# A vision-transformer tower on one core: both attention stages written out for all 64 pairs of images instead of loops of six pairs

## The chip, the core and the metric

One core of one Trainium2 chip runs the whole tower in one launch. The metric is device time in microseconds, from the median of three runs: 3527.46 us (3524.26 to 3533.41). One further execution was profiled; its time, 3519.67 us, belongs to the trace that is read here.

## What is computed

The input is 128 images of 2 x 104 x 104. The tower turns each into 169 tokens of 128 features, adds a first attention and then a second attention followed by a mixture of eight experts. The reference, cut to its steps:

```python
h = tok(x)                            # shifted copies, normalise, gamma/beta, 8x8 convolution
h = h + lsh_attention(layernorm(h))   # 8 heads of 16; queries serve as keys too
h = h + ffn(layernorm(h))             # attention, layer norm, gate, one expert of 8 per token

# lsh_attention, per image and head, 169 x 169:
scores = q @ q.T / sqrt(128)
same   = (bucket_i == bucket_j)       # buckets: 5 signs of q projected on hyperplanes
att    = softmax(scores * (30 + same))
out    = att @ v

# ffn:
o   = softmax(q @ k.T / 4) @ v @ Wo + bo
t   = layernorm(x + o) * g + b
e   = argmax(t @ gate_W + gate_b)     # the expert of each token
out = (gelu(t @ W1[e] + b1[e]) @ W2[e] + b2[e]) * max(softmax(...))
```

## The kernel before, in words

The tokens of all images stay on the chip, in `hT`. Four stages follow one another: `patch_tokens` (until about 310 us of the profile), `lsh_attention` (the first attention, to about 1690 us), `ffn_attention` (the second attention, the gate and the scatter of the rows to their experts, to about 2990 us) and `experts`.

Both attention stages work on pairs of images, 64 in all. Each of the five engines (PE, ACT, DVE, POOL, and SP, which issues most of the DMAs) has a program of its own, and a function `step(s)` that issues its share of the work around pair `s.i`. The stage is a software pipeline: in one step an engine works on several pairs, four ahead to three behind in the first stage (`LEAD, LAG = 4, 3`) and four ahead to six behind in the second. The engines meet through semaphores alone, which only count up, so a wait is for a count that depends on the pair.

`steps()` (line 383) calls `step` for all pairs on an engine. The first steps are written out: 4 steps of lead and then 6 (first stage) or 8 (second stage). Then comes a loop that runs on the engine itself (`eng.Fori`, line 389), whose body is six steps, `Step.UNROLL`, written out after one another. It turns 9 times in the first stage (54 pairs) and 8 times in the second (48 pairs). The last steps and the lag are written out again. Within a loop the number of the pair is a register: a wait for a count goes against a value that register arithmetic works out just before it, and an address such as `hT` at a pair is computed from the register too. In a written-out step both are constants.

`Step` (line 353) hides that difference: `s.i` is the pair (a number or a register expression), `number` a number that is right up to a multiple of six, from which buffers are chosen, and `it` the turn of the loop, or None in a written-out step. Some functions ask for `s.it is None` and then wait for a few more semaphores than in the loop; `has(d)`, which says whether pair `i + d` exists, is always true in the loop.

Lines that the prediction speaks of: on PE `scores` of the first stage (L580 and L585, the first matmuls of a step there), `buckets` (L596, L598), `numerators` (L685) and, in the second stage, `scores` (L1180, L1185), `keys` (L1308, L1310) and `tokens` (L1299, L1300, the last of a step); on ACT `same` (L752), which frees the tile that `buckets` writes; on DVE `products` (L829, one for each image, two in a pair) and `row_max` (L1448, four in a pair). L389 is the loop's own: its counter and its branch. L1655 is the loop of the experts stage, in a function `tiles` of its own.

Of the kernel before, what the change touches and what calls it, by code (L numbers as in the profile page):

```python
# [382 lines left out]
def steps(eng, lead, lag, loop0, step):  # L383


    count = (PAIRS - lead - loop0) // Step.UNROLL
    for i in range(-lead, loop0):
        step(Step(i, i))
    with eng.Fori(0, count) as it:  # L389
        for k in range(Step.UNROLL):  # L390
            step(Step(it * Step.UNROLL + (loop0 + k), loop0 + k, it))
    for i in range(loop0 + count * Step.UNROLL, PAIRS + lag):
        step(Step(i, i))

# [8 lines left out]
def lsh_attention(nc, hT, ident, a, drams):  # L403
# [10 lines left out]
    with ExitStack() as ctx:  # L414
# [68 lines left out]
        with nc.Block() as block:  # L483
            @block.sync
            def _(sp):
# [23 lines left out]
                def step(s):  # L509
# [53 lines left out]
                    if s.has(1):  # L563
                        store_max(s, 1)
                steps(sp, LEAD, LAG, LOOP0, step)


            @block.tensor
            def _(pe):
# [118 lines left out]
                def step(s):  # L688
# [35 lines left out]
                    if s.has(1):  # L724
                        maxima(s, 1)
                steps(pe, LEAD, LAG, LOOP0, step)


            @block.scalar
            def _(act):  # L730
# [52 lines left out]
                def step(s):  # L783
# [31 lines left out]
                    if s.has(2):  # L815
                        same(s, 2, 0, 2)
                        same(s, 2, 0, 3)
                steps(act, LEAD, LAG, LOOP0, step)


# [1190 lines left out]
```

## Time and profile before

| what | value |
|---|---|
| median of three runs | 3527.46 us |
| the profiled execution, its own time | 3519.67 us |
| its span, first to last instruction | 3517.5 us |
| mean granted TensorE clock | 0.883 |
| PE matmuls busy | 3066.6 us, 87% of the span |
| DVE busy | 2054.7 us, 58% |
| POOL busy | 1702.9 us, 48% |
| ACT busy | 1692.3 us, 48% |
| instructions | 98959 |

Between the profiled time and the span lie 2.2 us. The engines' shares are means over four stages. TensorE runs at one of two clocks, 2.4 or 1.2 GHz, and the profile gives the granted share: 1.00 is the first, 0.50 the second, a value between them a mixture over the stretch.

### The profile page before, as it was taken

How to read it: one execution, taken by the hardware profiler on the slowest of the kernel's cores; microseconds unless marked ns; L12 is line 12 of the kernel's file. 1: busy time of each engine (PE TensorE's matmuls, PEld its weight loads, DVE VectorE, ACT ScalarE, POOL GpSimd, SP SyncE). 2: the span in 40 equal slices, each digit the busy share in tenths (PEclk: the TensorE clock that was granted, in tenths of full speed). 3: DMA queues.
4: the chain of work that ended last, by engine and by line, in shares of the span. 5: the costliest groups of instructions: out<-in, count | busy, mean ns of one | idle time of the engine just before them, and what ended most of it. 6: DMA issues, size and time to landing. Idle time of an engine off the chain costs nothing. (4 is left out here: it accounts for less than half of the span.)

```text
span 3517.5 us, 98959 instructions
## 1 busy us (share of the span) xinstructions
PE 3066.6 (87%) x33498; PEld 1923.8 (55%) x33499; DVE 2054.7 (58%) x3997; ACT 1692.3 (48%) x2899; POOL 1702.9 (48%) x2918
## 2 busy tenths in 40 slices
PE   4996998988988988989489999999999998388887
PEld 2442554544544544545256666666666665277776
DVE  8994565665655655656245555555555554355554
ACT  3332565665655655656145544445444553144443
POOL 4773565555655555556223444444444445333333
PEclk8995787888887887888589999999999998699999
DMA  5311343444443433434201222122121223255554
GB/s 232 121 61 38 115 119 117 126 121 118 132 116 108 131 117 111 125 117 129 59 23 50 65 63 62 59 65 62 61 60 61 65 65 100 96 180 178 178 178 146
DMA packets 227278, 363.09 MB, mean 103 GB/s; under 512 B 66480, under 2 KB 132144, under 8 KB 225712
## 3 DMA queue, kind: packets, MB, share of 16 engines
q1 hardware_dynamic: 210480, 308.29, 29.2%
q0 software_dynamic: 15232, 37.98, 3.0%
q10 hardware_dynamic: 1152, 11.08, 0.8%
q8 instruction: 288, 4.72, 0.6%
q14 instruction: 126, 1.03, 0.1%
HBM read 299.40 MB, written 46.57 MB: 98 GB/s over the span
## 5 line engine op out<-in xcount | busy, mean ns | idle before, releaser
L931 POOL TENSOR_TENSOR lsh_scr<-lsh_scr,lsh_nmb 128x507 f32<-128x507 f32 x512 | 586.8, 1179 | 293.9 <-DMA lsh_nmb<-maxima 284.5
L1448 DVE TENSOR_REDUCE att_nmx<-att_s 128x6 f32<-128x1014 f32 x256 | 311.3, 1216 | 335.3 <-PE att_s L1185 334.7
L752 ACT ACTIVATE lsh_fac<-lsh_f,lsh_col 128x507 bf16<-128x507 f32 x512 | 350.4, 684 | 197.1 <-PE lsh_f L598 187.6
L829 DVE SCALAR_TENSOR_TENSOR lsh_scr<-lsh_fac,lsh_s 128x2028 f32<-128x2028 bf16 x128 | 290.2, 2267 | 207.2 <-PE lsh_s L585 207.2
L1354 ACT ACTIVATE att_prob<-att_s 128x1014 f32<-128x1014 f32 x256 | 260.4, 1017 | 202.6 <-PE att_s L1185 201.2
L1623 POOL DMA_INDIRECT t_sorted<-att_rows,att_dest x192 | 192.2, 1001 | 288.7 <-DVE att_dest L1551 246.0
L1780 POOL DMA_INDIRECT out<-moe_ys,moe_ids x176 | 170.3, 968 | 296.7 <-DVE moe_ys L1880 290.1
L837 DVE TENSOR_REDUCE lsh_nm<-lsh_scr 128x12 f32<-128x2028 f32 x128 | 289.0, 2258 | 0.2
L736 ACT ACTIVATE lsh_scr<-lsh_scr 128x1014 f32<-128x1014 f32 x256 | 266.1, 1040 | 35.3 <-POOL lsh_scr L931 21.7
L596 PE MATMUL lsh_f<-lsh_bits 32*128 32x169 bf16 x1024 | 176.2, 255 | 84.2 <-ACT lsh_fac L752 84.2
L217 PE MATMUL tok_pst<-tok_xg,tok_w 128*128 128x384 f32 (+1 forms) x520 | 203.3, 536 | 51.4 <-DMA tok_w<-in_wtok 29.3
L1180 PE MATMUL att_s<-att_kp,att_qp 32*128 32x169 f32 x2048 | 221.8, 335 | 24.9 <-issue 19.0
L1817 PE MATMUL moe_y<-hT,moe_hid 128*128 x1408 | 203.4, 288 | 44.2 <-issue 40.1
L596 PEld LDWEIGHTS lsh_f<-lsh_bits 32*128 32x128 bf16 x1024 | 57.5, 94 | 303.4 <-issue 159.8
L1180 PE MATMUL att_s<-att_qp,att_kp 32*128 32x169 f32 x2048 | 220.4, 333 | 0.2 <-DVE att_nmx L1448 0.2
L1817 PEld LDWEIGHTS moe_y<-hT,moe_hid 128*128 128x128 f32 x1408 | 171.0, 191 | 81.4 <-issue 79.8
L1808 PE MATMUL moe_h<-moe_xt,moe_w 128*128 128x128 f32 x1408 | 196.8, 284 | 7.9 <-DVE moe_pre L1867 5.7
L1600 POOL TENSOR_TENSOR att_nwt<-att_rstd 128x16 f32<-128x16 f32 x213 | 46.3, 217 | 323.8 <-DVE att_rstd L1481 312.7
L1867 DVE TENSOR_TENSOR moe_pre<-moe_h,hT 128x512 f32<-128x512 f32 x176 | 121.7, 692 | 138.0 <-PE moe_h L1808 137.0
L1180 PEld LDWEIGHTS att_s<-att_kp,att_qp 32*128 32x128 f32 x2048 | 154.6, 188 | 67.4 <-issue 60.3
L1808 PEld LDWEIGHTS moe_h<-moe_xt,moe_w 128*128 128x128 f32 x1408 | 173.1, 194 | 20.9 <-issue 15.7
L217 PEld LDWEIGHTS tok_pst<-tok_xg,tok_w 128*128 128x128 f32 x520 | 95.1, 193 | 158.4 <-issue 61.5
(259 smaller groups left out, 7088.5 us busy)
## 6 DMA issues: line engine op xcount, KB each, us to landing
lsh_nmb<-maxima SPq DMA_DIRECT2D x128, 676.0 KB, 4.6
moe_w<-in_w SPq DMA_DIRECT2D x176, 256.0 KB
lsh_nmb<-maxima SPq DMA_DIRECT2D x256, 169.0 KB, 5.2
moe_xs<-t_sorted SPq DMA_DIRECT2D x176, 129.0 KB
att_rb<-reciprocals SPq DMA_DIRECT2D x64, 338.0 KB
tok_blk<-in_xblk SPq DMA_DIRECT2D x14, 896.0 KB, 4.5
hT<-in_ximg ACTq DMA_DIRECT2D x8, 1352.0 KB, 9.9
tok_pat<-in_xpatch SPq DMA_DIRECT2D x13, 832.0 KB, 6.2
```

The lines of the kernel that those rows point to most:

```text
L217: last = nc.tensor.matmul(acc, w_sb[:, s, :], xg[g % NX][:, s, 0:m * IMG], start=s == 0, stop=s == SRC - 1)
L596: mm(ps_f[:, g * T:(g + 1) * T], b[at, g, im, 0:128], b[at, g, im, 0:T], start=True, stop=True)
L736: fn(p[:, 2 * x:2 * x + 2, :], p[:, 2 * x:2 * x + 2, :], ACT.Exp, scale=scale).then_inc(sem("exp"), 1)
L752: fn(fac[im][:, j, :], ps_f[:, 0:3 * T], ACT.Relu, bias=col[:, 3:4], scale=2.0).then_inc(sem("fe"), 1)
L829: nc.vector.scalar_tensor_tensor(scr[s.mod(1, 2)][im][:], fac[im][:], 30.0, ps_s[:, :, 0:3 * T], ALU.add, ALU.mult).then_inc(sem("stt"), 1)
L837: nc.vector.tensor_reduce(nm[im][:, :, 0:4].rearrange("p x j -> p j x"), scr[s.mod(1, 2)][im][:, :, :].rearrange("p j (x t) -> p j x t", t ...
L931: nc.gpsimd.tensor_tensor(v, v, nmb[im][:, :, j, :], ALU.add).then_inc(sem("sub"), 1)
L1180: mm(ps_s[:, j, g * T:(g + 1) * T], w[at, g, im, 0:128], x[at, g, im, 0:T], start=True, stop=True)
L1354: fn(prob[im][:, j:j + 2, :], ps_s[:, j:j + 2, 0:3 * T], ACT.Exp, scale=scale).then_inc(sem("exp"), 1)
L1448: nc.vector.tensor_reduce(nmx[im][:, :, 32 * j + D:32 * j + D + 33:32].rearrange("p x j -> p j x"), ps_s[:, j:j + 2, 0:3 * T].rearrange("p ...
L1808: last = nc.tensor.matmul(ps_h[p][:, f * 128:(f + 1) * 128], w1[k][:, f * 128:(f + 1) * 128], xt[p][:], start=True, stop=True)
L1817: last = nc.tensor.matmul(ps_y[p][:, 0:E], hid[p][:, f, :], w2_sb[:, bass.ds(e * (FC * E) + f * E, E)], start=f == 0, stop=f == FC - 1)
```

## The change

`steps()` no longer makes a loop on the engines. The same 54 and 48 pairs are written out, by a loop of the program that builds the kernel. The turn is given as 0, not None, so that `has` stays true and the additional waits of written-out steps are not made; the pair's number is now a constant, and with it every count that is waited for and every address. `tiles`, the loop of the experts stage, stays a loop.

```diff
@@ -386,9 +386,8 @@
     count = (PAIRS - lead - loop0) // Step.UNROLL
     for i in range(-lead, loop0):
         step(Step(i, i))
-    with eng.Fori(0, count) as it:
-        for k in range(Step.UNROLL):
-            step(Step(it * Step.UNROLL + (loop0 + k), loop0 + k, it))
+    for i in range(loop0, loop0 + count * Step.UNROLL):
+        step(Step(i, i, 0))
     for i in range(loop0 + count * Step.UNROLL, PAIRS + lag):
         step(Step(i, i))
```

Every line below moves up by one. The order of instructions is shown at the end of a six-pair body on PE. First the first attention; the names are tiles of that stage (`lsh_s` scores, `lsh_f` bucket products, `lsh_g` two shared accumulators). Before:

```order
L685 MATMUL lsh_g<-lsh_osb,lsh_sel 128x338 x2
L54 REGISTER_ALU
L596 MATMUL lsh_f<-lsh_bits 128x169 x2
L598 MATMUL lsh_f<-lsh_bits 64x169 x2
L629 MATMUL lsh_g<-ident,lsh_nm 32x128 x2
L631 MATMUL lsh_g<-ident,lsh_nm 32x41 x2
L389 REGISTER_ALU
L389 COMPARE_AND_BRANCH
```

The branch goes back to the body's first row, an L580 matmul behind one register instruction. Of the change, the same place:

```order
L684 MATMUL lsh_g<-lsh_osb,lsh_sel 128x338 x2
L595 MATMUL lsh_f<-lsh_bits 128x169 x2
L597 MATMUL lsh_f<-lsh_bits 64x169 x2
L628 MATMUL lsh_g<-ident,lsh_nm 32x128 x2
L630 MATMUL lsh_g<-ident,lsh_nm 32x41 x2
L579 MATMUL lsh_s<-lsh_qp 128x169 x8
L584 MATMUL lsh_s<-lsh_qp 64x169 x8
```

The register instructions and the branch are gone, and the next pair's scores follow at once. The matmuls of the body stand nine times after one another, in the order of the loop.

Second, the end of a body of the second attention on PE (`att_s` scores, `att_hc` a copy of the pair's tokens). Before:

```order
L1310 MATMUL att_g<-att_xh,att_wk 128x338
L1296 ISA
L1299 MATMUL att_g<-ident,att_hc 41x128
L1300 MATMUL att_g<-ident,att_hc 128x128
L389 REGISTER_ALU
L389 COMPARE_AND_BRANCH
```

Of the change:

```order
L1309 MATMUL att_g<-att_xh,att_wk 128x338
L1298 MATMUL att_g<-ident,att_hc 41x128
L1299 MATMUL att_g<-ident,att_hc 128x128
L1179 MATMUL att_s<-att_kp,att_qp 128x169 x2
L1179 MATMUL att_s<-att_qp,att_kp 128x169 x2
```

Here too register work (ISA, REGISTER_ALU) and branch are gone; the body's matmuls stand eight times after one another.

## Rows read from the trace of the kernel before

**Rows 1.** The page's second part: granted clock in 40 equal slices of the span.

```profile
PEclk8995787888887887888589999999999998699999
```

**Rows 2.** Instructions of line L389: duration ns min/median/max, first and last start us.

```profile
L389 PEldq COMPARE_BRANCH  x17: 83/3732/5664, 592.4 to 2823.3; - x17
...
L389 ACTq COMPARE_BRANCH  x17: 40/45/58, 592.6 to 2824.9; - x17
...
L389 DVEq COMPARE_BRANCH  x17: 50/56/72, 593.2 to 2823.8; - x17
```

**Rows 3.** Instructions of line L1655, the experts' loop.

```profile
L1655 PEldq COMPARE_BRANCH  x20: 76/208/236, 3096.1 to 3487.8; - x20
```

**Rows 4.** Waits of PE, 300 to 1700 us: total us, times, longest us.

```profile
PE lsh_f L596 <- ACT lsh_fac L752: 84.2, 70, 1.8
PE lsh_s L580 <- issue: 33.7, 8, 5.4
PE lsh_s L585 <- issue: 10.7, 8, 1.6
```

**Rows 5.** Waits of PE, 1760 to 2950 us.

```profile
PE att_s L1180 <- issue: 19.0, 9, 3.0
```

**Rows 6.** Timeline of DVE, first product of a pair: start us, duration, [idle before].

```profile
410.26 2.27 DVE L829 SCALAR_TENSOR_TENSOR lsh_scr<-lsh_fac,lsh_s 128x2028 f32<-128x2028 bf16 x1 [1.97 <-PE lsh_s L585]
...
451.12 2.27 DVE L829 SCALAR_TENSOR_TENSOR lsh_scr<-lsh_fac,lsh_s 128x2028 f32<-128x2028 bf16 x1 [0.99 <-PE lsh_s L585]
...
757.26 2.27 DVE L829 SCALAR_TENSOR_TENSOR lsh_scr<-lsh_fac,lsh_s 128x2028 f32<-128x2028 bf16 x1 [1.09 <-PE lsh_s L585]
...
792.09 2.27 DVE L829 SCALAR_TENSOR_TENSOR lsh_scr<-lsh_fac,lsh_s 128x2028 f32<-128x2028 bf16 x1 [1.09 <-PE lsh_s L585]
...
1423.95 2.27 DVE L829 SCALAR_TENSOR_TENSOR lsh_scr<-lsh_fac,lsh_s 128x2028 f32<-128x2028 bf16 x1 [1.09 <-PE lsh_s L585]
...
1485.41 2.27 DVE L829 SCALAR_TENSOR_TENSOR lsh_scr<-lsh_fac,lsh_s 128x2028 f32<-128x2028 bf16 x1 [1.09 <-PE lsh_s L585]
...
1512.31 2.27 DVE L829 SCALAR_TENSOR_TENSOR lsh_scr<-lsh_fac,lsh_s 128x2028 f32<-128x2028 bf16 x1 [7.60 <-PE lsh_s L585]
...
1533.09 2.27 DVE L829 SCALAR_TENSOR_TENSOR lsh_scr<-lsh_fac,lsh_s 128x2028 f32<-128x2028 bf16 x1 [1.09 <-PE lsh_s L585]
...
1635.27 2.27 DVE L829 SCALAR_TENSOR_TENSOR lsh_scr<-lsh_fac,lsh_s 128x2028 f32<-128x2028 bf16 x1 [0.90 <-PE lsh_s L585]
```

**Rows 7.** Timeline of DVE, first maximum of a pair in the second attention.

```profile
1902.29 1.22 DVE L1448 TENSOR_REDUCE att_nmx<-att_s 128x6 f32<-128x1014 f32 x1 [1.97 <-PE att_s L1185]
...
2826.20 1.22 DVE L1448 TENSOR_REDUCE att_nmx<-att_s 128x6 f32<-128x1014 f32 x1 [1.92 <-PE att_s L1185]
...
2844.22 1.22 DVE L1448 TENSOR_REDUCE att_nmx<-att_s 128x6 f32<-128x1014 f32 x1 [1.97 <-PE att_s L1185]
...
2898.27 1.22 DVE L1448 TENSOR_REDUCE att_nmx<-att_s 128x6 f32<-128x1014 f32 x1 [1.97 <-PE att_s L1185]
```

**Rows 8.** Stretches: length us, then busy us of PE, PEld, DVE, ACT, POOL, PEclk, DMA.

```profile
1504.50:1521.60 17.10, 12.41 (x88) 6.16 (x88) 5.83 (x6) 5.96 (x10) 10.63 (x13) 0.60 0.31 88
...
1542.00:1562.50 20.50, 19.24 (x206) 10.62 (x205) 12.81 (x17) 12.69 (x21) 12.29 (x21) 0.83 0.41 124
757.20:774.60 17.40, 16.14 (x207) 9.46 (x206) 13.51 (x16) 12.72 (x21) 11.85 (x18) 1.00 0.52 148
2481.60:2502.70 21.10, 18.36 (x262) 12.12 (x263) 9.25 (x27) 7.96 (x15) 8.20 (x18) 0.92 0.16 49
...
2844.20:2898.20 54.00, 53.27 (x796) 35.13 (x792) 31.38 (x87) 27.73 (x48) 24.55 (x55) 1.00 0.21 65
```

**Rows 9.** DMA queues that carry instructions, 2838 to 2910 us: packets, MB.

```profile
q8 instruction: 8, 0.13, 0.9%
q14 instruction: 4, 0.03, 0.2%
```

## The prediction

> **What bounds the kernel now.** I read the stages first, then what one pair costs inside each, then what happens where a loop turns.
>
> In both attention stages PE is the engine that the others wait for. In a pair of the first attention PE's matmuls fill 19.24 of 20.50 us while DVE, ACT and POOL stay under 13 us; in three pairs of the second they fill 53.27 of 54.00 us [rows 8]. DVE's first product and first maximum of each pair wait for PE's scores [rows 6, 7]. So time that PE loses there is lost to the whole.
>
> The two stages have different paces. The second runs at the full clock, 2.4 GHz (granted 1.00), within a turn of the loop [rows 8]. The first does not: inside a turn the granted clock is 0.83, so a third of each pair runs at 1.2 GHz, and the pair takes 20.5 us. The engine had stopped in every pair before that, for `same` on ACT to free the bucket tile: 70 such waits, 84.2 us together [rows 4], 1.2 us each. Behind one turn the clock stayed at 1.00 for some pairs and these took 17.4 us (34.83 us for the two from 757.26 to 792.09 us) [rows 6, 8].
>
> At a turn, the branch on PE takes 3.7 us as a median, up to 5.7 us; the same branch on ACT takes 0.045 us and on DVE 0.056 us [rows 2]. The experts' loop, whose body is much shorter, branches on PE in 0.21 us [rows 3]. So PE's long body is what makes its branch dear. There are 17 branches, of which two leave a loop: 8 backward ones in the first stage and 7 in the second. The waits of PE agree with these counts: before L580, the first matmul of the body, 8 stops of 33.7 us in all, ended by nothing but the issue, a little further (L585) 8 more of 10.7 us, and in the second stage 19.0 us [rows 4, 5]. That is 63.4 us of PE standing still, and when it starts again the clock is low: 0.60 from 1504.5 to 1521.6 us, 0.92 over the pair after a turn of the second stage [rows 8]. The kernel's own slices show the first stage at 7 to 8 tenths and the second at 9 [rows 1].
>
> **The change, part by part.** *The backward branches go.* What a turn costs I take from the pairs' pace rather than from the stops, because it then holds the slow clock behind a stop too.
>
> First attention: from pair 6 (451.12 us) to pair 61 (1635.27 us) lie 55 pairs in 1184.15 us with all 8 turns [rows 6]. Inside a turn a pair takes (1485.41 - 1423.95) / 3 = 20.49 us. Without turns: 55 x 20.49 = 1127.0 us, **57.2 us less**. As a check, one turn alone: the pair from 1485.41 to 1512.31 us takes 26.90, the next 20.78; over 2 x 20.49 that is 6.7 us, and 57.2 / 8 = 7.1.
>
> Second attention: from pair 8 (1902.29 us) to pair 57 (2826.20 us) lie 49 pairs in 923.91 us with all 7 turns [rows 7]. Here the pace without a loop is on the trace itself, in the steps that are written out behind it: (2898.27 - 2844.22) / 3 = 18.02 us. Without turns: 49 x 18.02 = 883.0 us, **40.9 us less**, 5.8 a turn.
>
> *The register arithmetic goes,* on all engines. In the second stage it is already in that difference, since 18.02 us is the pace of written-out steps. In the first, written-out pairs before the loop (410.26 to 451.12 us, two pairs) took 20.43 us each against 20.49 [rows 6]: at most 55 x 0.06 = 3.3 us more. I count it at nothing, because the low clock sets that pace and because these two pairs are the only witness.
>
> *Waits and order* stay. PE's matmuls stand in the order of the body, nine and eight times, and the additional waits of written-out steps are not made. No DMA is moved on a queue. Branches on ACT, DVE, POOL and SP go as well; at 0.05 us under PE's work they are worth nothing either way.
>
> *The instructions have to come from memory once, in order.* PE fetched its whole body again at each turn already, so it fetches no more than before. The other four engines now get new instructions for each pair. The nearest rows are the written-out steps at the end of the second stage: in 72 us queue 8 brought 8 packets of about 16 KB and queue 14, the other engines', 4 of about 8 KB [rows 9], and in the same stretch the pace was 18.02 us with PE filled to 53.27 of 54.00 us [rows 7, 8]. I take nothing, with a dearest bound of a branch's stop for each packet, worked out as a rival below.
>
> The sum: 57.2 + 40.9 = 98.1 us; against the profiled execution's own time, 3519.67 - 98.1 = **3421.6 us**. That execution was 7.8 us below the median of the runs shown. Part of this can be that it had more of the 17.4 us pairs: the two above alone spare 2 x 20.49 - 34.83 = 6.2 us, which the sum gives up. If the 7.8 us are of this kind, the runs end at 3421.6 as well, otherwise at 3429. I say **3424 us**.
>
> A rule that speaks against the change: the Trainium skill (Advanced Engine Details and Errata, section Control Flow Timing) gives a compare-and-branch about 108 ns. By that the 15 branches would be worth an estimated 1.6 us and the result would be 3518 us. ACT's and DVE's branches are of that order or below; PE's median is 3.7 us, so the measurement decides, and the sum goes by it.
>
> **The rivals.**
>
> *The full clock holds in the first stage (faster still).* Had the stops at the turns been what drops the clock, all 55 pairs would take 17.4 us: 3421.6 - 55 x (20.49 - 17.42) = 3253 us. For it: such pairs exist, in a stretch with granted clock 1.00. Against it: the stop on ACT stays in every pair, within a turn the pace is 20.49 us pair after pair with clock 0.83, three or more pairs away from any turn, and the written-out pairs before the loop ran at 20.43. The only pairs of 17.4 us came just behind a turn, which no longer disturbs the pace. The Trainium skill (TensorE: Matmul & The Clock Gate, Why this matters for your kernels) asks for no long idle gaps between bursts of matmuls to keep the clock; by that rule this rival would be the forecast, and the trace shows a low clock behind idle of only 1.2 us a pair. Chance 0.10, most of it for a part of the pairs: a third of them gives 3421.6 - 18 x 3.07 = 3366 us.
>
> *Instruction fetch of the other engines stands in the way (slower).* One mechanism: a packet of instructions for ACT, DVE, POOL or SP is not there in time, the engine stops, PE waits for it. Four packets in four pairs make one a pair [rows 9]; over 103 pairs that is 103. At the price of PE's branch (3.7 us) they cost 381 us; if half of each is hidden, 191, and the result is 3612 us. It decides against the change where more than 98.1 / 103 = 0.95 us of each packet is exposed. For it: the stop at a branch shows that a fetch nobody asked for in time costs microseconds. Against it: written-out pairs with that very traffic show no such stop, and patch tokens, prologue and end of both stages are written out too. Chance 0.07.
>
> *Only part of the stop goes.* Behind a turn something else might hold the next pair, for instance the maxima that come back by DMA. If only half of the gain comes, 3519.67 - 49 = 3471 us. Against it: behind a turn DVE sits 7.60 us for PE's scores [rows 6], and L580 and L1180 themselves are released by nothing but the issue. Chance 0.07. That the change does nothing is excluded: the order of instructions shows no branch left in either stage.
>
> **How the numbers follow.** The forecast has 0.76. 0.3% of 3527 is 11 us, about what a measurement of this kernel can tell from no change. The forecast, the full clock and the half gain are all faster by more; the fetch rival is slower where it goes beyond 0.95 us, and could fall near nothing in between. Faster 0.90, same 0.03, slower 0.07. The range goes down to 3365 us (a third of the first stage's pairs at the full clock) and up to 3465: the least that should go is PE's idle of 63.4 us, 3456.3, and 7.8 for the median makes 3464. It leaves out most of the slower rival, a longer full clock and the half gain.
>
> **What would show it.** Right: no branch at all between 310 and 2990 us; no stop "issue" before the scores at L579 and L1179; pairs of 20.4 to 20.5 us all through the first stage with granted clock 0.83, and of 18.0 us through the second with 1.00; the second stage 41 us shorter, the first 57. Wrong: stops of microseconds ended by "issue" on ACT, DVE, POOL or SP while packets of queue 14 arrive (the slower rival); a granted clock of 1.00 over many pairs and a pace of 17.4 us (the faster one); or the pair's stop on ACT growing, which would mean that the order of waits matters and not only the branch.

## The result, and the profile after

The changed kernel takes 3427.17 us as a median, the kernel before in the same comparison 3530.28 us: a ratio of 0.9705 with a 95% interval of 0.9682 to 0.9727, so 3% faster. One of its four executions took 4052.75 us at a granted clock of 0.62 and is left out of the ratio; the median of the other three is 3425.57 us. The forecast was 3424 us. The profiled execution took 3421.68 us, 3419.8 of them span; the sum for a profile had been 3421.6.

The start of the first product of a pair and of the first maximum, which answer to [rows 6, 7], here from the timeline of DVE after the change (start us, duration, engine, line, idle before):

```profile
443.70 2.27 DVE L828 SCALAR_TENSOR_TENSOR lsh_scr<-lsh_fac,lsh_s 128x2028 f32<-128x2028 bf16 x1 [0.99 <-PE lsh_s L584]
...
1570.11 2.27 DVE L828 SCALAR_TENSOR_TENSOR lsh_scr<-lsh_fac,lsh_s 128x2028 f32<-128x2028 bf16 x1 [0.99 <-PE lsh_s L584]
...
1843.18 1.22 DVE L1447 TENSOR_REDUCE att_nmx<-att_s 128x6 f32<-128x1014 f32 x1 [1.97 <-PE att_s L1184]
...
2726.00 1.22 DVE L1447 TENSOR_REDUCE att_nmx<-att_s 128x6 f32<-128x1014 f32 x1 [1.97 <-PE att_s L1184]
```

With these starts the span divides as follows (us; the differences of the starts here and in [rows 6, 7]):

| stretch | before | after | difference |
|---|---|---|---|
| to pair 6 of the first attention | 451.12 | 443.70 | -7.4 |
| pairs 6 to 61 | 1184.15 | 1126.41 | -57.7 |
| on to pair 8 of the second attention | 267.02 | 273.07 | +6.1 |
| pairs 8 to 57 | 923.91 | 882.82 | -41.1 |
| to the end of the span | 691.30 | 693.80 | +2.5 |

The two stretches that had loops gave 98.8 us. The three others hold the same code as before. They differ by 7.4, 6.1 and 2.5 us, and these differences happen to cancel to 1.1. The first of them is no effect of the change: a later kernel of this study with the same code up to there (the one with the long body in the experts stage) reaches pair 6 at 450.95 us. So the agreement of the whole to 0.1 us is luck; that of the two stretches to 0.7 us together is not.

The same two stretches in the view of stretches, first of the kernel before, then after (length; busy us of PE, PEld, DVE, ACT, POOL; granted clock; DMA share and GB/s):

```profile
451.10:1635.30 1184.20, 1070.41 (x11222) 590.83 (x11220) 719.70 (x881) 698.85 (x1155) 683.89 (x1158) 0.82 0.41 120
1902.30:2826.20 923.90, 889.37 (x12944) 582.44 (x12940) 516.10 (x1421) 453.47 (x784) 405.03 (x883) 0.98 0.21 62
```

```profile
443.70:1570.10 1126.40, 1057.12 (x11222) 585.13 (x11220) 719.04 (x880) 697.68 (x1155) 681.38 (x1155) 0.83 0.44 126
1843.20:2726.00 882.80, 870.95 (x12944) 574.36 (x12940) 513.40 (x1422) 452.52 (x784) 401.03 (x883) 1.00 0.22 65
```

The work is the same. PE was not busy for 113.8 us of the first stretch and is now for 69.3; in the second it was 34.5 and is 11.9. The rest is clock: with the same matmuls PE's busy time fell by 13.3 and 18.4 us. PE's waits, 300 to 1640 and 1700 to 2850 us after the change, answer to [rows 4, 5]:

```profile
PE lsh_f L595 <- ACT lsh_fac L751: 84.1, 69, 1.4
```

```profile
PE att_s L1179 <- issue: 1.0, 3, 0.7
```

No stop before the scores of the first stage (L579, L584) is left in that answer, and of the second stage's 19.0 us there remains 1.0. The stop of each pair on ACT is what it was: 84.1 against 84.2 us. The pairs of the first stage take 20.48 us, one like the other (1126.41 / 55), at a granted clock of 0.83; those of the second 18.02 (882.82 / 49) at 1.00. The queues that carry instructions, queue 8 for PE and queue 14 for the other engines, brought 251 and 123 packets instead of 288 and 126 (the profile's page, third part):

```profile
q8 instruction: 251, 4.11, 0.6%
q14 instruction: 123, 1.01, 0.1%
```

So the written-out program is longer, and yet fewer instructions were brought: 5.12 MB instead of 5.75.

### The profile page after: what moved, and what is told of

It reads as the page before. It is cut to its first block and busy times, and to the rows that moved or that the text cites. A ratio compares the mean times of both kernels' runs of the same rounds, so it can differ in the third digit from the quotient of the medians.

```text
span 3419.8 us, 92801 instructions
## 1 busy us (share of the span) xinstructions
PE 3031.8 (89%) x33498; PEld 1908.7 (56%) x33499; DVE 2053.2 (60%) x3997; ACT 1689.6 (49%) x2899; POOL 1696.6 (50%) x2918
## 3 DMA queue, kind: packets, MB, share of 16 engines
q14 instruction: 123, 1.01, 0.1%
## 5 line engine op out<-in xcount | busy, mean ns | idle before, releaser
L595 PE MATMUL lsh_f<-lsh_bits 32*128 32x169 bf16 x1024 | 171.3, 249 | 84.1 <-ACT lsh_fac L751 84.1
L1816 PE MATMUL moe_y<-hT,moe_hid 128*128 x1408 | 202.7, 287 | 46.2 <-issue 40.8
L1816 PEld LDWEIGHTS moe_y<-hT,moe_hid 128*128 128x128 f32 x1408 | 170.4, 191 | 85.3 <-issue 84.9
L1807 PE MATMUL moe_h<-moe_xt,moe_w 128*128 128x128 f32 x1408 | 197.0, 284 | 5.8 <-DVE moe_pre L1866 3.6
L1807 PEld LDWEIGHTS moe_h<-moe_xt,moe_w 128*128 128x128 f32 x1408 | 172.6, 193 | 18.6 <-issue 13.1
```

The source lines that it names most:

```text
L595: mm(ps_f[:, g * T:(g + 1) * T], b[at, g, im, 0:128], b[at, g, im, 0:T], start=True, stop=True)
L1807: last = nc.tensor.matmul(ps_h[p][:, f * 128:(f + 1) * 128], w1[k][:, f * 128:(f + 1) * 128], xt[p][:], start=True, stop=True)
L1816: last = nc.tensor.matmul(ps_y[p][:, 0:E], hid[p][:, f, :], w2_sb[:, bass.ds(e * (FC * E) + f * E, E)], start=f == 0, stop=f == FC - 1)
```

## The experiments

The time agrees with the sum, but that does not say which engine's loop had cost it. My theory named PE's branch alone. The first two kernels divide the change by engine.

**Only PE written out, and only the others.** In `steps()`:

```diff
+    if eng.engine == mybir.EngineType.PE:
+        for i in range(loop0, loop0 + count * Step.UNROLL):
+            step(Step(i, i, 0))
+    else:
         with eng.Fori(0, count) as it:
...
```

and the same with `not` for the other one.

> Only PE's program is written out; ACT, DVE, POOL and SP keep their loops of six pairs and the register arithmetic. Theory (the gain is PE's backward branch: its stop of 3.7 us median and the low clock behind it): all of the gain, 3427 us, within 10 us of the written-out kernel; pairs of 20.48 us in the first attention and 18.0 to 18.1 us in the second without the long pairs at a turn. Rival (the gain is shared by all engines: register arithmetic before each wait, branches of the other engines): half of it or less, 3475 us or more, with long pairs still at the turns of the other engines.

> PE keeps its loop; ACT, DVE, POOL and SP are written out. Theory: no gain, 3530 us within 0.3% (11 us), with PE's stops before its first scores as in the kernel before (33.7, 10.7 and 19.0 us) and pairs of 27 to 28 us at the turns. Rival of shared gain: about 3480 us. Rival of exposed instruction fetch on the four engines: above 3540 us, with waits ended by issue on them.

Measured: with only PE written out 3472.26 us, 0.9861 (0.9816 to 0.9905) of the kernel before; with only the others 3460.96 us, 0.9814 (0.9773 to 0.9856). Both expectations of the theory failed, each by some 45 to 70 us. With PE alone about half of the gain is missing. The waits of that kernel, ACT from 443 to 1601 us and DVE from 1870 to 2768:

```profile
ACT lsh_scr L740 <- issue: 11.6, 6, 2.1
```

```profile
DVE att_nmx L1452 <- issue: 21.4, 7, 3.3
```

DVE stands still 7 times for 3 us, once at each of the 7 turns of the second stage, and nothing but the issue ends it. The pairs at these turns take 19.3 to 19.6 us instead of 18.1, the ones behind them up to 18.3. DVE's stop had been in the kernel before too, but there DVE waits even longer at a turn, for the scores of PE, which stands still itself. At one turn (the branch is at 2482.1 us):

```profile
2488.02 1.22 DVE L1448 TENSOR_REDUCE att_nmx<-att_s 128x6 f32<-128x1014 f32 x1 [5.41 <-PE att_s L1185]
```

PE's stop is the longer one and hides DVE's; taken away alone, it leaves DVE's to be paid. This and 0.1 us in each pair between the turns make the second stage's stretch 14.5 us longer than with everything written out.

The first stage is another matter. Its stretch is 31.2 us longer, and ACT does show 6 stops of 2 us at its turns. But PE does not wait for them: its only stop there is the usual one in each pair, 73.2 us in 55 pairs (1.33 us each; 69.3 us and 1.26 with everything written out), also in the pairs with a turn. What is longer are 9 single pairs of 23.3 us, four to six pairs apart, and eight of them hold no turn. Here is one of them, and behind it the pair in which ACT's loop turns (at 714.8 us):

```profile
672.70:696.00 23.30, 21.88 (x205) 11.99 (x204) 12.80 (x16) 12.73 (x21) 14.22 (x25) 0.72 0.36 113
696.00:716.70 20.70, 19.37 (x207) 10.79 (x206) 12.79 (x16) 11.75 (x20) 11.05 (x21) 0.83 0.43 123
```

The long pair had a granted clock of 0.72. The pairs between the long ones take 20.58 us instead of 20.48, and PE's stop in them is 0.09 us longer, as the register arithmetic that ACT and DVE still do would make it. So in this stage the price lies in the pace and in the clock, not at the turns. That the 0.1 us in each pair are what brings the long pairs fits the trace, but no run shows it, since none has the register arithmetic without the turns.

The other kernel keeps PE's stops, as expected. Its waits of PE, 300 to 1640 us:

```profile
PE lsh_s L584 <- issue: 31.1, 8, 5.0
PE lsh_s L589 <- issue: 10.2, 8, 1.5
```

The two pairs at each of its 8 turns in the first stage take 382.6 us together, 54.8 more than 16 x 20.49: 6.9 us a turn, though no other engine branches. The sum's 7.1 is net of the fast pairs in the kernel before; reckoned as here, its two pairs at a turn cost 8.3 us over 2 x 20.49. Its second stretch takes 918.9 us, 5.0 less than before. What makes it 65 us faster than the kernel before is mostly the first stage's clock: 15 of its 55 pairs took under 18.6 us, against 4 before and none after the change.

```profile
445.70:1578.60 1132.90, 1024.59 (x11222) 574.39 (x11220) 721.66 (x881) 696.92 (x1155) 686.21 (x1153) 0.85 0.43 125
1849.90:2768.80 918.90, 885.90 (x12944) 581.45 (x12940) 514.28 (x1421) 452.64 (x784) 400.97 (x883) 0.98 0.21 62
```

At 3.1 us a pair these spare 46 us; the 4 of the kernel before spared 11, so they make 35 of the 51 us by which this stage is shorter. Another 11 come from the cheaper turns. So the time of this kernel alone would have misled: PE's branch costs most of the price at each turn, and most of the gain came from elsewhere. Why more pairs ran at the full clock is not shown.

**A body of twelve pairs.**

```diff
-    UNROLL = 6
+    UNROLL = 12
```

> Loops kept on all engines, with a body of twelve pairs instead of six: 3 backward branches in the first attention instead of 8, 3 in the second instead of 7. Theory (a fixed price for each turn, 57.2/8 = 7.1 us in the first and 40.9/7 = 5.8 us in the second): 3427 + 3 x 7.1 + 3 x 5.8 = 3466 us. Rival (the price of a turn grows with the length of the body, twice as much for twelve pairs): 3505 us. Rival (the gain is the register arithmetic of each pair): four fifths of the pairs still pay it, about 3510 us.

Measured: 3443.19 us, 0.9761 (0.9720 to 0.9803); the profiled execution took 3458.67. A price for each turn it is, not for each pair: PE stops 3 times in the first stage, for 16.2 us before the scores and 3.3 a little further. The three turns cost 7.9 us each in the first stage (two pairs at a time, over 20.49) and 6.8 in the second (over 18.02); bodies half as long cost 8.3 and 5.4 by the same reckoning, so the price does not double with the length. (Of the 102 pairs 96 are still in a loop, more than the four fifths of the last rival.) The median lies 23 us below the theory's figure, the profiled execution 7; in the profile 5 pairs of the first stage took under 18.6 us, which is 16 us. The times ranged from 3436 to 3459.

This kernel also shows what makes an engine stop. I measured, for every turn, the time from the end of the branch to the start of the first register instruction of the next turn, on ACT, DVE, POOL and SP; the length of a body is counted in the built program:

| engine, stage | body of six: instructions | us behind the branch | of twelve: instructions | us |
|---|---|---|---|---|
| ACT, first | 284 | 2.5 to 3.6 | 548 | 4.3 to 4.7 |
| DVE, first | 234 | 0.2 to 0.3 | 456 | 4.1 to 4.7 |
| POOL, first | 221 | 0.2 | 437 | 2.4 to 2.9 |
| SP, first | 232 | 0.3 | 451 | 3.4 to 4.0 |
| ACT, second | 224 | 0.2 | 434 | 2.4 to 2.6 |
| DVE, second | 347 | 3.2 to 3.4 | 680 | 2.7 to 2.8 |
| POOL, second | 236 | 0.2 | 467 | 2.5 to 2.8 |
| SP, second | 114 | 0.2 | 213 | 0.2 to 0.3 |

With 236 instructions or fewer the engine goes on at once, with 284 or more it stops for microseconds. Five rows change sides when their body doubles.

**Which of the four others.** The same edit of `steps()`, with loops kept on POOL and SP alone (`eng.engine not in (Pool, SP)`), and on ACT and DVE alone.

> POOL and SP keep their loops, PE, ACT and DVE are written out. Theory (a turn costs where the body is too long to be kept: on the traces so far the first instruction behind the branch came after 0.2 to 0.3 us on engines whose body has 236 instructions or fewer, and after 2.4 us or more where it has 284 or more; POOL's bodies have 221 and 236, SP's 232 and 114): no long pair at any turn, 3427 us within 11. Rival (every loop costs, by its branch or by the register arithmetic of its pairs): part of the 45 us by which the kernel with only PE written out was slower than the one with all written out, 3440 us or more.

> ACT and DVE keep their loops, PE, POOL and SP are written out. Theory (ACT's body of 284 instructions in the first attention and DVE's of 347 in the second do not stay, and their stops behind the branch, 2.4 to 3.6 us and 3.2 to 3.4 us, come out once PE no longer stops at the same moment): all of the 45 us again, 3472 us within 11, pairs of 23.3 us at the turns of the first stage and 19.3 of the second. Rival (they come from POOL and SP): 3427 to 3440 us.

Measured: 3425.22 us, 0.9702 (0.9649 to 0.9755), and 3469.80 us, 0.9836 (0.9784 to 0.9888). Loops on POOL and SP cost nothing that these times show, branches and register arithmetic included: the two stretches took 1126.24 and 882.97 us, within 0.2 us of those without loops. All that was missing with PE alone comes from ACT and DVE. The second kernel's time is as the theory had it; the place is so in the second stage only. DVE at a turn there, from its timeline:

```profile
2004.68 1.22 DVE L1452 TENSOR_REDUCE att_nmx<-att_s 128x6 f32<-128x1014 f32 x1 [3.00 <-issue]
```

Its two stretches are 36.8 and 14.4 us longer than with everything written out. In the second stage the turns explain most, about 7 x 1.5 = 10 us, and the rest is 0.1 us in each pair between turns (18.12 against 18.02). In the first stage there are 11 pairs of 23.3 us, which is 11 x 2.9 = 31 us, and the other pairs take 0.1 us more (20.58 against 20.48); none of the 11 holds one of the 8 turns, and the pairs with a turn took 20.4 to 20.7. So the pairs of 23.3 us at the turns, which the theory expected, were there but not at the turns.

**A long body where PE's branch was cheap.** In `tiles`, on the written-out kernel:

```diff
-    with eng.Fori(0, SLOTS // BODY - 2) as it:
-        for c in range(BODY):
-            step(it * BODY + (c + BODY), c, it + 1)
+    many = 5 if eng.engine == mybir.EngineType.PE else 1
+    with eng.Fori(0, (SLOTS // BODY - 2) // many) as it:
+        for k in range(many):
+            for c in range(BODY):
+                step(it * (many * BODY) + (c + BODY + k * BODY), c, it * many + (k + 1))
```

> The written-out kernel, and in the experts stage PE's loop (and only PE's) gets five times the body: 4 turns of 40 tiles instead of 20 turns of 8, 848 instructions in the built program instead of 172; the work and its order are unchanged. Theory (a long body makes PE's branch dear, wherever it is): its three backward branches take 3 to 5.7 us instead of 0.21, PE stops there for 2.5 us or more each time ended by issue, and the time is 3427 + 10 to 20 us. Rival (the price belongs to the attention stages, or to 15 turns at which all engines branch at once): branches stay at about 0.2 us and the time at 3427 us or slightly below.

Measured: the branch as expected, the time not. PE's branches of the experts stage, which answer to [rows 3] (x4, the last of them leaves the loop):

```profile
L1655 PEldq COMPARE_BRANCH  x4: 83/3751/4215, 3090.7 to 3401.7; - x4
```

They take 3.7 to 4.2 us, with only PE's body longer. Between two of them queue 8 brings 9 packets (3091 to 3193 us), and in the same stretch with the short body none: the long body is brought anew at each turn, the short one is not. But the kernel takes 3425.26 us (0.9695, 0.9677 to 0.9712), no more than with the short body; in the profiles, the stage from its first to its last DVE addition grew from 450.0 to 453.5 us, too little to be told in the time. Behind each of the three branches PE stands still for 3.5 to 4.0 us, 10.9 in all, of which the view puts one down to the issue and two to DVE. PE's waits ended by issue before L1816 (here L1818) fell from 39.6 us in 109 to 14.9 in 32, but those for DVE before L1807 (here L1809) rose from 3.3 us in 13 to 24.8 in 49, so only about two thirds of the three long stops are paid for.

**The stop of each pair.** The stop on ACT that stays was to be the reason for the low clock of the first stage. On ACT, `outputs` waits for PE's numerators, and the `same` behind it frees the tile that PE wants next. In the written-out kernel:

```diff
                     if s.has(0):
                         exponentials(s, 0, 1, 0)
-                        outputs(s, 0, 0)
                     if s.has(2):
                         same(s, 2, 0, 2)
+                    if s.has(0):
+                        outputs(s, 0, 0)
+                    if s.has(2):
                         same(s, 2, 0, 3)
```

> The written-out kernel with one call moved on ACT: in the first attention, outputs of the current pair (which waits for PE's numerators) goes behind the third bucket evaluation instead of ahead of it, so that PE's fourth bucket product no longer waits for ACT behind its own numerators. Theory (the 1.2 us stop in each pair is what lowers the clock for a third of the pair): the 84 us of waits of the bucket product for ACT nearly vanish, the granted clock in the first attention goes from 0.83 to 1.00, pairs take between 16.1 us (PE's busy time in a pair at the full clock) and 17.4 us, the whole between 3427 - 55 x 4.4 = 3185 and 3427 - 55 x 3.1 = 3257 us. Rival (PE then stops for something else, the clock stays at 0.83): pairs of 20.5 us, 3427 us within 11. Rival (the clock falls whatever the stop): pairs of 19.2 us at 0.83, about 3357 us.

Measured: 3318.29 us, 0.9421 (0.9380 to 0.9461), between the theory and the third rival. The first stage's stretch, and what ACT and PE wait for in it (447 to 1465 us):

```profile
447.00:1464.60 1017.60, 951.96 (x11222) 546.66 (x11220) 756.37 (x880) 689.63 (x1155) 693.81 (x1158) 0.93 0.48 140
```

```profile
ACT lsh_scr L735 <- POOL lsh_scr L932: 107.8, 74, 2.5
```

```profile
PE lsh_f L595 <- ACT lsh_fac L751: 64.0, 63, 2.3
```

The clock rose to 0.93 and a pair takes 18.5 us. The stop did not vanish: over the same pairs it fell only from 69.3 to 64.0 us. ACT now gets to the exponentials before POOL has subtracted the maxima, and sits there while PE waits for the tile; that this is the reason is tested by the last run below. What changed is where the stops lie. Often two pairs alternate now:

```profile
483.00:502.20 19.20, 19.20 (x206) 10.65 (x204) 13.57 (x17) 12.63 (x21) 12.68 (x21) 0.82 0.44 135
502.20:520.60 18.40, 16.16 (x206) 9.48 (x204) 14.11 (x17) 12.47 (x21) 12.64 (x22) 1.00 0.45 140
```

The first had no stop and a clock of 0.82, the second 2.2 us of stops and 1.00. Of the 55 pairs 23 had a clock under 0.98, and 22 of these came right behind a pair with a stop (of 0.3 us or more); of the 32 others 16 did. So the low clock comes behind a stop, but not behind each. The even pace of 20.48 us is gone. The same move in the looped kernel:

> The kernel before, loops kept on all engines, with the one call moved on ACT as in the run with that call moved in the written-out kernel (3318 us). Theory (the price of the turns and the stop of each pair are two things that add up): 3318 + 98 = 3416 us, between 3400 and 3430. Rival (the call's move gains only in a written-out program): about 3525 us. Rival (with the clock higher between the turns a turn costs less): below 3400 us.

Measured: 3420.54 us, 0.9698 (0.9648 to 0.9749). The theory's sum was 3416. In the whole, the turns and the stop of each pair add up; stage by stage not as well. The loops make the first stage's stretch 72 us longer here and the second's 47, where they had made it 58 and 41, and the rest of the span gives 14 back. Moving the two waiting exponentials back as well:

```diff
-                    if s.has(0):
-                        exponentials(s, 0, 0, 0)
...
                         same(s, 1, 1, 2)
+                    if s.has(0):
+                        exponentials(s, 0, 0, 0)
...
-                        exponentials(s, 0, 1, 0)
                         outputs(s, 0, 0)
+                        exponentials(s, 0, 1, 0)
```

> The written-out kernel with the call moved, and two more moved on ACT in the first attention: the first exponentials of each image of the current pair go one place further back, behind the bucket evaluation that PE needs next, because ACT now waits there for POOL (107.8 us in 74 waits). Theory (PE's remaining 64 us of stops come from ACT sitting in that wait): PE's stops for the bucket tile fall below 20 us, the granted clock in the stage goes from 0.93 towards 1.00, pairs of 16.3 to 17.4 us, 3197 to 3258 us. Rival (POOL and the maxima that come back by DMA set the pace): pairs stay at 18.5 us, 3318 us within 11.

Measured: 3300.55 us, 0.9350 (0.9297 to 0.9404), 18 us under the other and with intervals that overlap. The stretch of the 55 pairs took 1014.1 us, 3.5 less. PE's waits in the stage, 447 to 1450 us:

```profile
PE lsh_g L628 <- DVE lsh_nm L837: 49.0, 35, 2.4
PE lsh_f L595 <- ACT lsh_fac L751: 0.4, 1, 0.4
```

The stop for the bucket tile is gone, as the theory had it, and another has taken its place: PE now waits for DVE's maxima, at a granted clock of 0.91. Of the theory the cause of that stop came true and the pace did not; the pace, 18.4 us, is the rival's. Here 28 of 30 pairs with a clock under 0.98 came behind a pair with a stop, and 7 of the 25 others. No run was without stops, and what would be needed for that was not tried. It has the lowest median of the study.

## Why the prediction was right, and where its reason was not

*The sum.* It gave 57.2 and 40.9 us; the two stretches gave 57.7 and 41.1. The paces behind it came true to a hundredth of a microsecond: 20.48 (20.49 was taken) and 18.02. It held because the price of a turn was taken from the pairs' pace and not from PE's stops. Stops alone would have given 63.4 us; PE's idle time fell by 67.2, and the clock behind the stops made the rest. The check on one turn (6.7 us) looked better than it was: the turn in the pair from 1485.41 us is one of the cheap ones, the eight cost 8.3 us on average over 2 x 20.49, and the sum's 7.1 comes out because the fast pairs behind two of the turns are subtracted. (The fetch rival's 103 pairs are 102, 54 and 48, which changes nothing.)

*The median.* 3424 was a choice between 3421.6 and 3429; the median is 3427.17. That the profiled execution met 3421.6 to 0.1 us is luck, as said above.

*The step that failed,* without harm to the sum, is the one on the other engines: "Branches on ACT, DVE, POOL and SP go as well; at 0.05 us under PE's work they are worth nothing either way", and with it the register arithmetic of the first stage, counted at nothing. The 0.05 us are the branch instruction. On DVE in the second stage the next instruction comes 3.2 to 3.4 us later, and the view of the branch line does not show that; once PE no longer loops it costs 1.5 us a turn. In the first stage ACT's next instruction comes 2.5 to 3.6 us later; once PE no longer loops it does not wait for that either, but the loops on ACT and DVE cost 31 us there, in 0.1 us a pair and in pairs at a clock of 0.72 away from the turns. Under PE's own loop none of this showed: the pairs inside a turn took 20.49 us. So it did no harm to the sum, which takes all loops away at once. It did to the reason: with PE's loop alone gone, the time is 3472 us, not 3427. What of the 31 us is register arithmetic stays open.

*The long body* was named as what makes a branch dear, for PE. The experts' loop with a long body shows it for PE, and the table over the lengths shows the stop behind the branch for the others. The figure of the Trainium skill that was weighed against it (a compare-and-branch of about 108 ns, Advanced Engine Details and Errata, Control Flow Timing) is above the 45 and 56 ns that the instruction took on ACT and DVE and far below PE's 3.7 us [rows 2]; that section does not speak of what follows a branch.

*The full clock in the first stage* did not come: 0.83 and 20.48 us in every pair, as forecast. So the rival's idea of the cause (the turns) was wrong, but part of its gain was there to be had by another edit: in the runs with a call moved on ACT, 34 of the 37 pairs behind a pair without a stop ran at 0.98 or more, and 50 of the 53 pairs under that came behind a stop. That the clock would be full without any stop is not shown. The Trainium skill asks for no long idle gaps between bursts of matmuls (TensorE: Matmul & The Clock Gate, Why this matters for your kernels); the trace has a clock of 0.83 with stops of only 1.3 us, one in each pair.

*Exposed instruction fetch* did not come either: the four engines fetched their new instructions at one packet or so a pair, and none of their stops is seen to cost PE time. Its sign was there all the same: in the two stages after the change, 67.7 us of stops on ACT before `lsh_osb` (60) and 100.5 us on POOL before `att_oh` (52) are put down to the issue. The kernel before has stops at the same two places, put down mostly to PE and to a DMA, and PE waits for `att_oh` no more than before (9.0 us in 3 against 8.2 in 3).

*Half of the gain* was given 0.07 for another reason (maxima by DMA). Something does stand behind PE's stop, the loops on ACT and DVE; only because the change takes all loops away together was it not paid.

## What to carry to other kernels

When a loop on the engines turns, look on every engine for the time from the branch to the next instruction, not at the branch itself: the longest stop hides the others, and taking one engine's away can show the next. Then look whether the bounding engine waits there at all: ACT's stop of 2 us in the first stage cost nothing, DVE's of 3 us in the second cost 1.5. Take the price of a turn from the pace of the work, with and without a turn, since that holds the clock and whatever overlaps. And a body that just fits is worth having: POOL and SP could have stayed loops at no cost that was measured.

## What the runs showed of the hardware that was not expected

A body of up to 236 instructions on ACT, DVE, POOL or SP branched back in 0.2 to 0.3 us, one of 284 or more stopped for 2.4 to 4.7 us. The Trainium skill (Runtime: NRT & Kernel Launch, Instruction fetch mechanics) says that a branch to a target outside the two pages that an engine holds has to wait for a fetch, and that most engines hold 512 instructions. The first agrees with the stops; if all of the second could be kept for a loop, the bodies of 284, 347, 434 and 456 instructions would have stayed, and they did not. The packets of queue 14 were of about 8 KB (1.01 MB in 123), half of queue 8's. It brought 96 packets with loops on POOL and SP, 123 without loops and 153 with loops on ACT and DVE: loops whose body fits spare fetches, and loops whose body does not fit add some.

The first stage keeps an exact pace: 20.48 us in the pairs 6 to 60 after the change, to within 0.02 us, with the clock at 1.2 GHz for a third of each. It is left easily: with loops on ACT and DVE each pair took 0.1 us more and every fourth to sixth 23.3 us, and in the kernel that keeps PE's loop alone 15 of 55 pairs were 2 to 3 us shorter. Why it holds so firmly, and what leaves it, was not settled.
